# Attention and channel-mix block: first norm on POOL in stages, channel mix in turns inside the step loop, residual sum by an ACT copy and POOL

**Trace summary.** One profiled execution on the slowest core, in us unless ns is written; L12 is line 12 of the kernel. 1 busy time (PEld: TensorE's weight loads), 2 busy tenths in 40 slices (PEclk: granted clock), 3 DMA queues, 4 the chain that ended last, 5 costly groups with the idle time before them and its releaser, 6 DMA issues.

```text
span 382.4 us, 8336 instructions
## 1 busy us (share of the span) xinstructions
PE 319.5 (84%) x2832; PEld 183.7 (48%) x2832; DVE 322.1 (84%) x582; ACT 233.1 (61%) x432; POOL 164.5 (43%) x288
## 2 busy tenths in 40 slices
PE   5968757989999999999999999999999884877700
PEld 2534334644556455455555555555555433555500
DVE  2887679888999999999999999999999425699974
ACT  2332310657777677677687687777768764755533
POOL 8654430333353333433443344334433430567633
PEclk9999985599999999999999999999999998899965
DMA  4499982122423422332333323332240100000007
GB/s 149 165 259 351 341 303 68 29 70 70 121 73 77 108 61 63 102 93 59 87 90 82 87 65 78 85 89 65 78 101 18 31 2 1 1 2 0 0 2 219
DMA packets 25848, 35.79 MB, mean 94 GB/s; under 512 B 5328, under 2 KB 15312, under 8 KB 25808
## 3 DMA queue, kind: packets, MB, share of 16 engines
q1 hardware_dynamic: 25808, 35.28, 32.7%
HBM read 22.15 MB, written 12.58 MB: 91 GB/s over the span
## 4 chain that ended last, share of the span: by engine, by line
PE 40%; DVE 28%; SPq 10%; issue 9%; DMA 4%; ACT 4%; POOL 2%; DVEq 1%; POOLq 0%; ACTq 0%
DVE nmax L644 15%; PE ps_av L420 12%; PE single L382 10%; PE pair L348 7%; SPq L225 3%; PE single L446 3%; SPq L226 3%; DVE nmax_t L673 2%; PE pair L335 2%; DMA sin<-in_rope_sin 2%; DVE stats L699 2%; PE pair L300 1%; PE single L429 1%; DMA xt<-in_x_t 1%; SPq L234 1%
## 5 line engine op out<-in xcount | busy, mean ns | idle before, releaser
L545 ACT ACTIVATE probs<-single 128x512 f32<-128x512 f32 x320 | 172.3, 598 | 70.9 <-PE single L382 69.9
L644 DVE TENSOR_REDUCE nmax<-pair 128x8 f32<-128x1024 f32 (+2 forms) x160 | 188.2, 1211 | 11.5 <-PE pair L335 11.4
L891 POOL TENSOR_SCALAR_AFFINE_SELECT probs<-probs 128x512 f32<-128x512 f32 x128 | 79.7, 634 | 141.0 <-ACT probs L545 140.9
L382 PE MATMUL single<-qa,ka 64*128 64x384 f32 (+3 forms) x512 | 88.2, 374 | 4.8 <-DMA qa<-nmax_t 2.4
L420 PE MATMUL ps_av<-probs,vs 128*32 128x512 f32 (+3 forms) x1024 | 89.1, 444 | 0.1
L348 PE MATMUL pair<-ka,qa 62*128 62x512 f32 (+3 forms) x512 | 73.8, 354 | 12.2 <-DVE nmax L644 9.9
L382 PEld LDWEIGHTS single<-qa,ka 64*128 64x128 f32 x512 | 48.2, 191 | 68.8 <-ACT probs L545 59.3
L348 PEld LDWEIGHTS pair<-ka,qa 62*128 62x128 f32 x512 | 47.4, 197 | 19.7 <-DVE nmax L644 13.2
L335 PE MATMUL pair<-of_key,of_query 64*128 64x256 bf16 (+1 forms) x320 | 45.8, 271 | 0.0
L300 PE MATMUL pair<-xt,wqk_t 128*128 128x512 f32 x64 | 33.0, 664 | 11.5 <-DMA xt<-in_x_t 11.4
L861 POOL TENSOR_TENSOR rot<-rot_a,rot_b 128x512 f32<-128x512 f32 x16 | 22.8, 1430 | 19.7 <-DVE rot_b L640 13.7
(11 more groups left out here) (71 smaller groups left out, 293.7 us busy)
## 6 DMA issues: line engine op xcount, KB each, us to landing
ka<-k_rows SPq DMA_DIRECT2D x128, 64.0 KB, 2.6
qa<-q_rows SPq DMA_DIRECT2D x128, 64.0 KB, 2.7
q_rows<-split SPq DMA_DIRECT2D x8, 512.0 KB, 4.1
k_rows<-split SPq DMA_DIRECT2D x8, 512.0 KB, 4.2
xt<-in_x_t SPq DMA_DIRECT2D x8, 256.0 KB, 5.1
k_rows<-split SPq DMA_DIRECT2D x8, 256.0 KB, 4.4
z_all<-in_x SPq DMA_DIRECT2D x8, 256.0 KB, 3.0
out<-z_all SPq DMA_DIRECT2D x4, 512.0 KB, 4.1
```

The lines of the kernel that those rows point to most:

```text
L382: return pe.matmul(bank_of("p2", n, t)[:, at:at + T - 128 * j], ka[rows, cc, tok + 128 * j:tok + 128 * j + 128], qa[rows, cc, tok + 128 * ...
L545: act.activation(probs[:, n % 2, t, :], bank_of("p2", n, t)[:, :], ACT.Exp, scale=SCALE).then_inc(S["exp_done"], 1)
L644: return dve.tensor_reduce(dst, src, AX.X, ALU.max, negate=True)
L891: pool.affine_select(out=view, in_=view, compare_op=ALU.is_ge, fill=0.0, base=0, pattern=[[0, view.shape[1]], [1, 128]], channel_multiplie ...
```

**Starting point.**

| what | before |
|---|---|
| median of 3 runs | 382.9 us (381.93 to 383.82) |
| profiled execution: its own time / its span | 384.15 / 382.4 us |
| busy: PE, DVE, ACT, POOL | 319.5, 322.1, 233.1, 164.5 us |
| exponentials, ACT L545, x320 | 172.3 us, 598 ns each |
| row maxima, DVE L644, x160 | 188.2 us, 1211 ns each |
| mixed inputs, DVE L742, x16 | 12.8 us, 807 ns each |
| mix sum, POOL L919, x8 | 12.2 us, 1523 ns each |

**Computes.**

```python
def _layernorm(x, axis=-1, eps=1e-05):
    m = jnp.mean(x, axis=axis, keepdims=True)
    v = jnp.var(x, axis=axis, keepdims=True)
    return (x - m) / jnp.sqrt(v + eps)
...
        scores = jnp.einsum('bhqd,bhkd->bhqk', q, k) / np.sqrt(HEAD_DIM).astype(np.float32)
        causal = jnp.tril(jnp.ones((Tlen, Tlen), dtype=bool))
        scores = jnp.where(causal[None, None], scores, -jnp.inf)
        attn = jax.nn.softmax(scores, axis=-1)
        o = jnp.einsum('bhqk,bhkd->bhqd', attn, v)
        o = o.transpose(0, 2, 1, 3).reshape(Bsz, Tlen, D_MODEL)
        return jnp.einsum('bti,oi->bto', o, W_out)
...
            x_prev = jnp.concatenate([jnp.zeros((B, 1, C), x.dtype), x[:, :-1, :]], axis=1)
            xr = mu_r * x + (1.0 - mu_r) * x_prev
            xk = mu_k * x + (1.0 - mu_k) * x_prev
            r = jax.nn.sigmoid(jnp.einsum('btc,dc->btd', xr, W_r))
            k = jnp.einsum('btc,dc->btd', xk, W_k)
            k_act = jnp.square(jax.nn.relu(k))
            out = r * jnp.einsum('btc,dc->btd', k_act, W_v)
...
    x = _layernorm(x + _L0_attn_ref(x, L0_attn_W_qkv, L0_attn_W_out), axis=-1)
    x = _layernorm(x + _L0_ffn_ref(x, L0_ffn_W_r, L0_ffn_W_k, L0_ffn_W_v, L0_ffn_mu_r, L0_ffn_mu_k), axis=-1)
```

**Patch.** ScalarE now copies a batch's projection out of PSUM, POOL adds it to x in the next step, and VectorE takes the statistics one step later. POOL computes mean, rstd (by a power of -0.5) and shift of both norms in small chained operations; for batches 0 to 5 the first norm's are spread over four steps. ScalarE applies the first norm in place, one tile a step for most batches. The channel mix is no longer a loop behind the steps: a batch's turn begins at step 30 + n, with its parts at fixed places of STEP, over three to four steps. The gate is a tanh with half the argument, with 1 added and the value weights halved; the square moves from POOL to VectorE; the gated product has two buffers; each of the mix's four PSUM results has one bank. The outputs are normalised and stored in five groups (batches 0-1, 2-3, 4-5, 6, 7), the first ones between the turns.

```diff
-STEP = ("B1", "max", "p0", "av0", "p2", "B0", "av1", "p4", "A1", "turn", "C", "p6", "project", "unit",
-        "av3", "av2", "p8", "A0")
+STEP = ("B1", "x1t", "max", "p0", "av0", "p2", "B0", "fk", "av1", "p4", "A1", "fv", "turn", "C", "p6", "fr", "project",
+        "unit", "av3", "av2", "p8", "A0")
+MIX = NN - 2
+LAST = NN + 11
+TOGETHER = ((0, 1), (2, 3), (4, 5), (6,), (7,))
...
-    return (s - 6) // NG if s >= 6 and s % NG == 2 else None
+    return (s - 6) // NG if s >= 6 and s % NG == 2 and (s - 6) // NG < B else None
+def dve_tiles(bb):
+    return 1 if bb < B - 2 else 2
+def norm_step(bb, stage):
+    return NG * bb + 8 + (stage if bb < B - 2 else 0)
+def normal_step(bb, j):
+    return min(NG * bb + 12 + j, NN + 2) if bb < B - 2 else NN + 3 + bb - (B - 2)
...
-        ps_k, ps_r = [pair[s][:, 0:512] for s in range(2)], [pair[s][:, 512:1024] for s in range(2)]
+        ps_x1t, ps_k, ps_fv, ps_r = ps_qk
...
+            for i, together in enumerate(TOGETHER):
+                n0, n1 = together[0], together[-1] + 1
                 sp.wait_ge(S["out_ready"], i + 1)
                 sp.wait_ge(S["out_ready_act"], i + 1)
-                sp.wait_ge(S["out_ready_pool"], i + 1)
-                sp.dma_start(out_rows[i], z_all[:, bass.ds(2 * i * NB, 2 * NB), :]).then_inc(S["stored"], 16)
-            sp.wait_ge(S["stored"], 16 * (B // 2))
+                sp.dma_start(out[n0:n1].rearrange("b (i p) d -> p (b i) d", p=128),
+                             z_all[:, n0 * NB:n1 * NB, :]).then_inc(S["stored"], 16)
...
+            def mix_transposes(n):
+                if n == 0:
+                    pe.wait_ge(S["pair_free"], len(FIRST) * NN)
+                pe.wait_ge(S["x1_ready"], NB * (n + 1))
+                after(pe, S["scaled"], 2 * n)
+                for j in range(NB):
+                    mm = pe.transpose(ps_x1t[:, 128 * j:128 * j + 128], z_all[:, n * NB + j, :], ident[:, :])
+                mm.then_inc(S["x1_ps"], 1)
+            def mix_k(n):
+                if n == 0:
+                    pe.wait_ge(S["ffn_in"], 16)
+                pe.wait_ge(S["mix_k"], n + 1)
+                after(pe, S["relu_done"], n)
+                pe.matmul(ps_k, ffn_t[:, 1, :], mixed[:, n % 2, 1, :], start=True, stop=True).then_inc(S["fk_ps"], 1)
+            def mix_r(n):
+                pe.wait_ge(S["mix_r"], n + 1)
+                after(pe, S["gate_ready"], n)
+                for j in range(NB):
+                    mm = pe.matmul(ps_r[:, 128 * j:128 * j + 128], mixed[:, n % 2, 0, 128 * j:128 * j + 128],
+                                   ffn_t[:, 0, :], start=True, stop=True)
+                mm.then_inc(S["r_ps"], 1)
+            def mix_v(n):
+                if n == 0:
+                    pe.wait_ge(S["wv_ready"], 1)
+                pe.wait_ge(S["sq_done"], n + 1)
+                after(pe, S["gated_done"], n)
+                for j in range(NB):
+                    mm = pe.matmul(ps_fv[:, 128 * j:128 * j + 128], k_sq[:, n % 2, 128 * j:128 * j + 128],
+                                   ffn_t[:, 2, :], start=True, stop=True)
+                mm.then_inc(S["fv_ps"], 1)
...
+            for s in range(-2, LAST):
+                turn = s - MIX
                 for what in STEP:
                     if what in FIRST:
                         if s + 2 < NN:
                             first_pass(s + 2, what)
+                    elif what == "x1t":
+                        if 0 <= turn < B:
+                            mix_transposes(turn)
+                    elif what == "fk":
+                        if 0 <= turn - 1 < B:
+                            mix_k(turn - 1)
+                    elif what == "fr":
+                        if 0 <= turn - 1 < B:
+                            mix_r(turn - 1)
+                    elif what == "fv":
+                        if 0 <= turn - 2 < B:
+                            mix_v(turn - 2)
...
+            def mix_copy(n):
+                act.wait_ge(S["x1_ps"], n + 1)
+                after(act, S["mix_r"], n - 1)
+                copy(x1_t[:, n % 2, 1:T + 1], ps_x1t).then_inc(S["x1t_ready"], 1)
+            def mix_scaled(n, a, name):
+                after(act, S[name], n)
+                act.activation(scaled[:, a, :], ps_x1t, ACT.Copy, scale=mu[:, a:a + 1]).then_inc(S["scaled"], 1)
+            def mix_relu(n):
+                act.wait_ge(S["fk_ps"], n + 1)
+                after(act, S["sq_done"], n - 1)
+                act.activation(k_relu[:, n % 2, :], ps_k, ACT.Relu).then_inc(S["relu_done"], 1)
+            def mix_gate(n):
+                act.wait_ge(S["r_ps"], n + 1)
+                after(act, S["gated_done"], n - 1)
+                act.activation(gate[:, n % 2, :], ps_r, ACT.Tanh, scale=0.5).then_inc(S["gate_ready"], 1)
+            def normalise(at):
+                return act.activation(z_all[:, at, :], z_all[:, at, :], ACT.Identity, scale=rstd[:, at:at + 1],
+                                      bias=shift[:, at:at + 1])
+            def first_normalise(bb, j):
+                act.wait_ge(S["x1_shift"], bb + 1)
+                normalise(bb * NB + j).then_inc(S["x1_ready"], 1)
+            def outputs(i):
+                act.wait_ge(S["norm_ready"], i + 1)
+                for n in TOGETHER[i]:
+                    for j in range(dve_tiles(n), NB):
+                        last = normalise(n * NB + j)
+                last.then_inc(S["out_ready_act"], 1)
+            def batch_kept(bb):
+                act.wait_ge(S["sum_ps"], bb + 1)
+                after(act, S["z_ready"], bb)
+                copy(o_sum[:, :], bank_of("project", bb)[:, :]).then_inc(S["sum_kept"], 1)
...
+            for s in range(0, LAST):
+                scored, turn = s < NN, s - MIX
+                if turn == -1:
+                    act.wait_ge(S["mu_in"], 32)
+                    act.wait_ge(S["ffn_in"], 16)
+                    act.activation(ffn_t[:, 2, :], ffn_t[:, 2, :], ACT.Copy, scale=0.5).then_inc(S["wv_ready"], 1)
                 if scored:
-                    exps(s, 0, 6)
+                    exps(s, 0, 2)
+                if 0 <= turn < B:
+                    mix_copy(turn)
+                    mix_scaled(turn, 1, "mix_k")
+                if scored:
+                    exps(s, 2, 4)
+                if 0 <= turn - 1 < B:
+                    mix_relu(turn - 1)
+                if scored:
+                    exps(s, 4, 6)
+                if 0 <= turn < B:
+                    mix_scaled(turn, 0, "mix_r")
                 if batch_of(s) is not None:
                     batch_out(batch_of(s))
                 if scored:
                     exps(s, 6, 8)
+                if 0 <= turn - 1 < B:
+                    mix_gate(turn - 1)
                 if s >= 2 and s % 2 == 0 and (s - 2) // 2 < NU:
                     unit_out((s - 2) // 2)
+                if batch_of(s) is not None:
+                    batch_kept(batch_of(s))
                 if scored:
                     exps(s, 8, 10)
...
+                for bb in range(B):
+                    for j in range(NB):
+                        if normal_step(bb, j) == s:
+                            first_normalise(bb, j)
+                for i, together in enumerate(TOGETHER):
+                    if together[-1] == turn - 5:
+                        outputs(i)
...
-            def batch_sum(bb):
-                dve.wait_ge(S["sum_ps"], bb + 1)
-                dve.wait_ge(S["z_in"], 16 * (bb + 1))
-                z = z_all[:, bb * NB:bb * NB + NB, :]
-                dve.tensor_tensor(z, bank_of("project", bb)[:, :].rearrange("p (i d) -> p i d", i=NB), z,
-                                  ALU.add).then_inc(S["z_ready"], 1)
...
+            def mix_input(n, a, name, nth):
+                after(dve, S["r_ps"], n - 1)
+                dve.wait_ge(S["scaled"], 2 * n + nth)
+                dve.scalar_tensor_tensor(out=mixed[:, n % 2, a, :], in0=x1_t[:, n % 2, 0:T],
+                                         scalar=mu_rest[:, a:a + 1], in1=scaled[:, a, :],
+                                         op0=ALU.mult, op1=ALU.add).then_inc(S[name], 1)
+            def mix_square(n):
+                dve.wait_ge(S["relu_done"], n + 1)
+                after(dve, S["fv_ps"], n - 1)
+                dve.tensor_tensor(k_sq[:, n % 2, :], k_relu[:, n % 2, :], k_relu[:, n % 2, :], ALU.mult
+                                  ).then_inc(S["sq_done"], 1)
+            def mix_gated(n):
+                dve.wait_ge(S["fv_ps"], n + 1)
+                dve.wait_ge(S["gate_ready"], n + 1)
+                after(dve, S["z2_ready"], n - 1)
+                dve.scalar_tensor_tensor(out=gated[:, n % 2, :], in0=gate[:, n % 2, :], scalar=1.0, in1=ps_fv,
+                                         op0=ALU.add, op1=ALU.mult).then_inc(S["gated_done"], 1)
+            def last_sum(n):
+                dve.wait_ge(S["gated_done"], n + 1)
+                z = z_all[:, n * NB:n * NB + NB, :].rearrange("p i d -> p (i d)")
```

(146 more changed lines are left out.)

157 lines of the change are left out of this document (13 added, 144 removed).

**Effect.** Change in run time: +1.1%.

The changed kernel takes 387.74 us (median of 4 runs, 386.29 to 388.03) against 383.36 us before (4 runs, 381.93 to 384.14). The ratio is 1.0111, with a 95% interval of 1.007 to 1.0152: slower by 1.1%. The profiled execution took 386.29 us, the shortest of the four, with a span of 384.2 us.

What follows compares the result with a forecast made beforehand. TensorE and VectorE were taken to bound attention, the mix, second norm and store the 69 us behind. Last exponential 316.5, turns to 345.5, plus 2, 7, 3 and 6 gave 363.5, less 1: 362.5 us, range 355 to 371.

Steps and rivals of the forecast that it cites:

- Attention's long stretch: Attention before its last two steps: VectorE loses 0.7 us a batch, ScalarE gets 2.5 more; 1 us taken off.
- The last two attention steps: End of attention: ScalarE's copies, scalings and a gate between exponentials add about 3.5 us; last exponential ends near 316.5.
- Six mix turns at 4.8 us and a bubble of 2: Channel mix behind attention: six turns bring 345.5 us, then 2 us of waiting for the last batch's norm.
- The drain turns: Behind the six mix turns: two further turns that empty the mix, 7 us together.
- POOL's chain at the end: Behind the drain turns: POOL's chain of small operations for the norm, 3 us.
- the last tiles and the store: End of the kernel: last tiles and a store of one batch instead of two, 6 us.
- ScalarE's 2.5 us a batch: Long attention stretch: ScalarE gets 2.5 us more work a batch, being busy for 168 of 229 us.
- the square-root exchanges: Behind attention: the two square-root exchanges go; no separate size given.
- A rival whose number came close: TensorE waits 0.9 us in each of some 24 attention steps: 385 us; slower by over 0.5% had chance 0.04.

**Why the prediction was wrong.**

362.5 us were predicted, some 21 us faster, and 387.7 us were measured, 4.4 us slower than before. The range began at 355 and ended at 371.

**The main cause** is where the change put small work, not how much of it there is. The residual sum (attention's output added to x) and the statistics were moved onto a path through three engines and into the step that VectorE bounds; the norm's small operations were put on POOL as chains that others wait for. Three numbers show it. With the sum and the statistics put back on VectorE in the batch's own step (no copy on ScalarE, no sum on POOL) and the rest kept, the kernel took 376.2 us, 1.85% faster than before. With the statistics of four batches moved to the longest step alone, a group of four steps fell from 31.40 to 30.58 us. With those statistics moved and POOL's chains cut to three copies (the first norm's of batches 6 and 7, all of the second norm's), it took 369.0 us; that kernel does not compute these norms' means and roots.

**Attention's long stretch: predicted 1 us shorter, was 4 us longer.** From VectorE's first transpose of the maxima to the start of the last two steps it took 242.2 us for 238.0. The prediction credited VectorE with 0.7 us a batch less, and feared POOL's chains and ScalarE's extra pieces. Both were wrong. VectorE's busy share over the whole stretch, 215 of 229 us, hid that the step with the projection is full on TensorE (8.96 of 8.96 us) and the shortest is full on VectorE (6.68 of 6.76 us). Work taken from VectorE in the first gave back 0.3 us; the statistics put in the second cost 1.0 us; the step after the longest also grew, from 7.31 to 7.61 us, and the one after the shortest shrank by the same 0.3 us. That makes 0.75 us a batch. POOL's and ScalarE's additions cost nothing: with all of them kept and only the statistics moved the group took 30.58 us, and with the norm's stages and normalisations kept and the sum and statistics back in place 30.65 us, as before.

**The last two attention steps: predicted 3.5 us longer, were 5.0 us longer** (13.5 to 18.5 us, from the maxima transpose at the first one's start to the end of the last exponential). The mechanism (pieces of the mix between ScalarE's exponentials) was named; the term was too small. No run separates its parts. In the traces of the three kernels with a norm cut short, whose order is the same here, these steps took 19.5 to 20.0 us, and TensorE's granted clock was 0.66 over 5 us of the first of them, where it was 1.00 in the changed kernel's trace. So part of this term differs between executions.

**Six mix turns at 4.8 us and a bubble of 2: predicted 31 us, and this was the step that failed most.** A turn is counted from the transposes that open it. Of the 31 us, 26 fall between the turn of batch 2 and that of batch 7, five distances and the bubble; it took 38.4 us. The 4.8 us (argued as 4.7, summed as 4.8) is the 5.04 us of a batch before, less what VectorE no longer does, as if nothing in a turn waited for another batch's work. Two distances were 11.6 and 11.5 us, at the first norm of batches 6 and 7: ten small operations on POOL, seven of which have to end before the next may begin, 4.3 and 4.5 us in all. The first stood ahead of a mix sum that VectorE waited 5.1 us for. The second was needed itself, and began only when VectorE had come to batch 7's statistics. With these two chains cut to three copies each, the five distances took 31.4 us. With the sum and statistics back on VectorE and the chains whole, they took 31.2 us, and 6.0 of the 7.2 us gained came at the first long distance, where the chain of batch 6 began earlier and VectorE waited 2.0 us for the sum behind it, not 5.1. With only the mix sum moved ahead of the chain on POOL, the first of them fell to 6.6 us, but the second grew to 13.7 us. Before batch 7 TensorE still waits 4.4 us when the chain is short, and 5.3 us when its statistics are early, since the chain then stands behind one of the second norm on POOL. With both norms' chains cut it still waits 4.7 us, in a distance of 8.0 us; what sets that remains open. TensorE's clock has a small share in the first long distance: from 330 to 335 us it was 0.86 on average, and eight matmuls of the mix took 1.72 us for 1.05.

**The drain turns: predicted 11.8 us from the start of batch 7's turn (one turn and the two behind it) to VectorE's last statistics, were 14.2 us** (356.73 to 370.94). ScalarE's ten normalisations, 3.95 us in a row, stand there ahead of its copy for batch 7: the copy began 2.2 us behind the start of the turn's transposes, where it was 0.7 us in the turn before. That is 1.5 of the 2.4 us; no run takes it away, and the rest was not looked at.

**POOL's chain at the end: predicted 3 us behind the last statistics, was 9.6 us.** The prediction counted one chain. The last groups make three, and all their statistics come within 6 us, so the chains ran back to back from 367.8 to 380.5 us, 4.85 and twice 3.95 us. With them cut to copies the kernel ended 7.3 us earlier, counted from the turn of batch 7. On the other hand, the last tiles and the store took 3.6 us (380.57 to 384.2) where 6 were predicted.

**Right in the prediction:** ScalarE's 2.5 us a batch did not matter in attention, and the square-root exchanges went. The mix, freed of the waits above, does give back much of what was looked for: 369.0 us with the three edits. That this lies inside the range supports the direction and not the number, since that kernel leaves out the norm's operations that the prediction had priced at 3 us.

**A rival whose number came close.** The prediction said that the time would be 385 us if POOL's chains and ScalarE's pieces made TensorE wait 0.9 us in each of 24 attention steps. The measured 387.7 us lies near it by luck: the long stretch of attention grew by 4 us and not by 21, and not for that reason; POOL's chains held others up behind attention.

**The sum of what was off:** attention's long stretch 5 (4 longer, and not the 1 shorter), its last two steps 1.5, and 17.6 us behind the last exponential (47 predicted, 64.6 measured) are 24 us, less the 2.7 us by which the steps began earlier in this trace (58.86 for 61.59 us). The other six traces of edited kernels have 58.5 to 60.5 us there, so it differs by 2 us between executions, and no experiment looked at it. That explains 21.4 of the 21.7 us between 362.5 and the span of 384.2 us. The prediction added up places in a trace, and 3.5 us more lie between that span and the measured 387.7: the execution's own time is 2.1 us over its span, and this one was the shortest of the four, 1.45 us under their median.

**What to carry to other kernels.**

Before work is moved between steps, take the windows of each kind of step, not of the stretch: an engine that is nearly full over the whole has steps with room and steps without, and 0.8 us of work cost 1.0 us in one step and nothing in another two steps on. A chain of small dependent operations is priced by its number of links and by who stands behind it in its engine's order, not by its busy time; put what others wait for ahead of it, and count how many such chains fall due together at the end. Moving one thing ahead on such an engine can move the wait elsewhere: the sum put ahead of the chain gave 5.0 us at one place and took 2.2 us at the other. A mix turn's length is its longest wait for another batch, so follow the last batch through its slots by hand before dividing busy times.

**What the runs showed of the hardware.**

POOL's power operation on 128 partitions took 1.04 us for 4 columns and 1.67 us for 8, while the additions and products of the same shapes mostly took 0.20 to 0.24 us; the power is a fourth to a third of the chain. Where one of these waits for the one before, they start 0.34 to 0.39 us apart, with 0.14 to 0.18 us without work between them; the two pairs of the same chain without such a wait start 0.16 and 0.27 us apart. In the kernel before, VectorE's chain of the same operations went at 0.2 us a link (0.17 us of work). The Trainium skill, GPSIMD Engine Reference, section 2.1, says that consecutive Pool instructions are not a barrier between its cores and that a dependent one needs a wait on its producer's semaphore; these waits stand between the links here, and no run leaves them out. The same page, section 3.1, gives a measured ratio of 1.96 to VectorE for a two-input fp32 addition of 2048 elements; here, at 512 columns, POOL's sum took 1.26 to 1.72 us and VectorE's 0.70 us, 1.8 to 2.5 times, and the page's ratio lies within that.

What makes POOL's times differ stands beside them on VectorE. Mix sums took 1.26 to 1.28 us when VectorE was not at a mixed input (0.74 us, both tensors read from SBUF) as they began, and 1.64 or 1.65 us when one had begun 0.23 us earlier. Small operations show it more sharply. The first of batch 7's chain took 0.57 us and ended at 351.10, just behind a mixed input of VectorE that ended at 351.04; a product of 0.75 us ended at 361.35, behind a square of VectorE that ended at 361.25. Beside VectorE's gated product, which reads one tensor from SBUF and one from PSUM, a small operation took its 0.24 us (343.70). With the sum and statistics back on VectorE three operations of batch 7's chain were delayed beside VectorE's, by 1.1 us in all, and it took 5.1 us, where the last chain of the changed kernel, with no such neighbour, took 3.96 us.
